# Low halves last in split products, turned maxima ahead of the up product, a re-dealt diffusion, and mask and maxima as rows of the head blocks

## The diff under test

In `three` the product with the input's low part comes last, and in the gate, up and down products it alone waits for that low part. The turn of the maxima stands between the gate and the up product, and ScalarE copies them before its silu. In the first diffusion VectorE computes the weights, ScalarE the y part, and GpSimd starts its weight splits once the diffusion's input is done; in the later ones the parts stand in earlier slots, with ScalarE's two blocks in slots of their own. The bias step is split in two and moved one slot up, and there are six warm products, not eight. The memory tensors of queries and keys have a fourth place of 32 rows that holds mask, ones or maxima, and zeros, cleared by `clear_rows`; the strided loads of the blocks bring 32 rows each, not 24, the mask's and the maxima's own loads are gone, and `place_max` waits for its pair.

```diff
@@ -27,9 +27,14 @@
 NEG = -1.0e30
 GI, GJ = 4, 4
-ROW_MASK = 3 * DH * GJ
-ROW_MAX = ROW_MASK
+ROWS = 3 * DH * GJ
+ROWS_ALL = ROWS + DH * GJ
+ROWS_MASK, ROW_LATE = ROWS + GJ, ROWS + 2 * GJ
+ROWS_MAX = ROW_LATE + 2
 Q_SLOTS, K_SLOTS = ((0, 2), 1), ((0, 1), 2)
 VW = DH + 1
 COLS = 32
@@ -38,7 +43,7 @@
 PBUF = 3
-WARM_PRODUCTS = 8
+WARM_PRODUCTS = 6
 AHEAD = 3
 LAG = 3
@@ -46,7 +51,7 @@
 FINISH = ["lora_a", "lora_b", "key", "value", "x_natural"]
 FINISH_SLOT = {3: "lora_a", 5: "lora_b", 8: "key", 10: "value", 12: "x_natural"}
-SETUP_SLOT = {6: "bias", 9: "setup"}
+SETUP_SLOT = {5: "bias", 8: "setup"}
 DIFFUSE_SLOT, SIDE_SLOT, QUERY_SLOT, NATURAL_SLOT = 14, 16, 18, 20
 SIDE_AHEAD = 6
...
@@ -387,26 +391,41 @@
                     sp.wait_ge(aux_drained, n + 1)
                     sp.dma_start(blockwise(x3_d[TB * f:TB * f + TB]), x3_t[:]).then_inc(x3_stored, 16)
+            def clear_rows():
+                late = slice((NT - 1) * N, B * S)
+                sp.wait_ge(mask_kept, 16)
+                sp.dma_start(k_rows[ROWS:ROWS_MASK].rearrange("q i n -> (q i) n"),
+                             mask_row.rearrange("b s -> (b s)").unsqueeze(0).to_broadcast([GJ * GI, B * S])).then_inc(mask_stored, 16)
+                sp.wait_ge(keys_cleared, 1)
+                zeros = k_blk[0][:].rearrange("p i j s -> p (i j s)").bitcast(F32)
+                sp.dma_start(k_rows[ROWS_MASK:ROWS_ALL].rearrange("q i n -> (q i) n"), zeros[0:(ROWS_ALL - ROWS_MASK) * GI])\
+                    .then_inc(rows_cleared, 16)
+                sp.dma_start(q_rows[ROW_LATE:ROWS_ALL].rearrange("q i n -> (q i) n"), zeros[0:(ROWS_ALL - ROW_LATE) * GI])\
+                    .then_inc(rows_cleared, 16)
+                sp.dma_start(q_rows[ROWS:ROW_LATE, :, late].rearrange("q i n -> (q i) n"), zeros[0:(ROW_LATE - ROWS) * GI, 0:N])\
+                    .then_inc(rows_cleared, 16)
             def load_queries(b):
                 n, tok = b % 2, slice(b * S, b * S + S)
                 sp.wait_ge(rows_stored, rows_count("query", b // TB))
                 if b < 2:
-                    sp.wait_ge(mask_stored, 16)
-                    sp.wait_ge(keys_cleared, b + 1)
                     sp.wait_ge(queries_set, b + 1)
                 else:
                     sp.wait_ge(s_written, GI * (b - 1))
-                sp.dma_start(k_blk[n][ROW_MASK:ROW_MASK + 1].rearrange("p i j s -> p (i j) s").bitcast(F32),
-                             mask_row[b].unsqueeze(0).unsqueeze(0).to_broadcast([1, H, S])).then_inc(keys_loaded[n], 16)
-                sp.dma_start(q_pl[n][0:ROW_MASK].bitcast(F32), q_rows[:, :, tok]).then_inc(keys_loaded[n], 16)
+                sp.dma_start(q_pl[n][0:ROWS].bitcast(F32), q_rows[0:ROWS, :, tok]).then_inc(keys_loaded[n], 16)
             def load_blocks(b):
                 n, tok = b % 2, slice(b * S, b * S + S)
                 sp.wait_ge(rows_stored, rows_count("key", b // TB))
+                if b < 2:
+                    sp.wait_ge(rows_cleared, 16 * 3)
+                    sp.wait_ge(mask_stored, 16)
+                    sp.wait_ge(keys_cleared, b + 1)
                 for j in range(GJ):
-                    sp.dma_start(k_blk[n][j:ROW_MASK:GJ, :, j].bitcast(F32), k_rows[j:ROW_MASK:GJ, :, tok])\
+                    sp.dma_start(k_blk[n][j:ROWS_ALL:GJ, :, j].bitcast(F32), k_rows[j:ROWS_ALL:GJ, :, tok])\
                         .then_inc(keys_loaded[n], 16)
             def load_keys(b):
@@ -415,7 +434,7 @@
             def store_max(b):
                 sp.wait_ge(max_copied, b + 1)
-                sp.dma_start(max_d[:, :, b * S:b * S + S].rearrange("c h s -> (c h) s"), max_rows[b % 2][:])\
+                sp.dma_start(q_rows[ROWS:ROW_LATE, :, b * S:b * S + S].rearrange("q i s -> (q i) s"), max_rows[b % 2][:])\
                     .then_inc(max_stored[b % 2], 16)
             def load_pair(p):
@@ -424,24 +443,20 @@
                 sp.wait_ge(rows_stored, rows_count("key", (p * PAIR + PAIR - 1) // TB))
                 if p >= PBUF:
                     sp.wait_ge(st_written, GI * PAIR * (p - PBUF + 1))
+                if p * PAIR < B - TB:
+                    for stored in max_stored:
+                        sp.wait_ge(stored, 16 * (p + 1))
                 for j in range(GJ):
-                    sp.dma_start(q_blocks[n][j:ROW_MASK:GJ, :, j].bitcast(F32), q_rows[j:ROW_MASK:GJ, :, tok])\
+                    sp.dma_start(q_blocks[n][j:ROWS_ALL:GJ, :, j].bitcast(F32), q_rows[j:ROWS_ALL:GJ, :, tok])\
                         .then_inc(pair_loaded[n], 16)
-                sp.dma_start(k_plain[n][0:ROW_MASK].bitcast(F32), k_rows[:, :, tok]).then_inc(pair_loaded[n], 16)
-            def load_maxima(p):
-                n, tok = p % PBUF, slice(p * PAIR * S, (p + 1) * PAIR * S)
-                for stored in max_stored:
-                    sp.wait_ge(stored, 16 * (p + 1))
-                sp.dma_start(q_blocks[n][ROW_MAX:ROW_MAX + 2].rearrange("p i j n -> p (i j) n").bitcast(F32),
-                             max_d[:, :, tok]).then_inc(max_loaded[n], 16)
+                sp.dma_start(k_plain[n][0:ROWS].bitcast(F32), k_rows[0:ROWS, :, tok]).then_inc(pair_loaded[n], 16)
             def place_max(b):
                 n, half = b // PAIR % PBUF, slice(b % PAIR * S, (b % PAIR + 1) * S)
+                sp.wait_ge(pair_loaded[n], 16 * PAIR_DMAS * (b // PAIR // PBUF + 1))
                 sp.wait_ge(max_copied, b + 1)
-                sp.dma_start(q_blocks[n][ROW_MAX:ROW_MAX + 2, :, :, half].rearrange("p i j n -> p (i j) n").bitcast(F32),
+                sp.dma_start(q_blocks[n][ROW_LATE:ROW_LATE + 2, :, :, half].rearrange("p i j n -> p (i j) n").bitcast(F32),
                              max_rows[b % 2][:]).then_inc(late_max[b - (B - TB)], 16)
             def store_out(p):
@@ -499,7 +514,9 @@
                         load_side(t)
                     if t == 0 and k == 6:
                         sp.wait_ge(mask_ready, 1)
-                        sp.dma_start(mask_row, mask_sb[:]).then_inc(mask_stored, 16)
+                        sp.dma_start(mask_row, mask_sb[:]).then_inc(mask_kept, 16)
+                    if t == 0 and k == SLOTS - 1:
+                        clear_rows()
                     if t > 0 and k == SCORE_SLOT + GI:
                         load_keys(TB * (t - 1) + 2)
                     if t > 0 and k == SCORE_SLOT + 2 * GI:
...
@@ -522,15 +538,12 @@
             load_queries(done)
             load_queries(done + 1)
             load_pair(3)
-            load_maxima(3)
             stores_of("key", NT - 1, 0)
             load_blocks(done)
             load_blocks(done + 1)
             load_pair(4)
-            load_maxima(4)
             store_out(0)
             load_pair(5)
-            load_maxima(5)
             store_out(1)
             load_keys(done + 2)
             load_pair(6)
@@ -551,11 +564,13 @@
         def _(pe):
             mm, turn = nc.tensor.matmul, nc.tensor.transpose
-            def three(dst, w_h, w_l, x_h, x_l, start=True, stop=True):
+            def three(dst, w_h, w_l, x_h, x_l, start=True, stop=True, low=None):
                 mm(dst, w_h, x_h, start=start, stop=False)
-                mm(dst, w_h, x_l, start=False, stop=False)
-                return mm(dst, w_l, x_h, start=False, stop=stop)
+                mm(dst, w_l, x_h, start=False, stop=False)
+                if low is not None:
+                    pe.wait_ge(low[0], low[1])
+                return mm(dst, w_h, x_l, start=False, stop=stop)
             def diffuse(f):
                 pe.wait_ge(dif_ready, f + 1)
...
@@ -631,8 +646,8 @@
                 if t == 0 and c == 0:
                     pe.wait_ge(w_lo_done, 3 * e + 1)
                 wait(pe, silu_done, m - 1)
-                three(g_ps[m % 2][:], w_hi[:, e, 0, chunk], w_lo[:, e, 0, chunk], x1_hi[t % 2][:], x1_lo[t % 2][:])\
-                    .then_inc(g_written, 1)
+                three(g_ps[m % 2][:], w_hi[:, e, 0, chunk], w_lo[:, e, 0, chunk], x1_hi[t % 2][:], x1_lo[t % 2][:],
+                      low=(first_split, 1)).then_inc(g_written, 1)
             def up_product(t, k):
                 e, c = divmod(k, FC)
@@ -640,10 +655,11 @@
                 if c == 0:
                     if t == 0:
                         pe.wait_ge(w_lo_done, 3 * e + 2)
-                    pe.wait_ge(xg_ready, t * NE + e + 1)
+                    pe.wait_ge(xg_rounded, t * NE + e + 1)
                 wait(pe, act_lo_done, m - 2)
                 n = (t * NE + e) % 2
-                three(u_ps[m % 3][:], w_hi[:, e, 1, chunk], w_lo[:, e, 1, chunk], xg_hi[n][:], xg_lo[n][:]).then_inc(u_written, 1)
+                three(u_ps[m % 3][:], w_hi[:, e, 1, chunk], w_lo[:, e, 1, chunk], xg_hi[n][:], xg_lo[n][:],
+                      low=(xg_ready, t * NE + e + 1)).then_inc(u_written, 1)
             def down_product(m):
                 t, k = divmod(m, SLOTS)
@@ -653,16 +669,16 @@
                     pe.wait_ge(w_lo_done, 3 * e + 3)
                 if k == 0:
```

(95 more changed lines are left out.)

## What the kernel has to compute

```python
# 1 diffusion: second differences along both axes, and a reaction term
du = zX * lap_x(x) + zY * lap_y(x) + zR * x * (1 - x)
x = x + du
# 2 experts: 8 gated ones and a shared one, F = 512
g, u = einsum('bsd,edf->ebsf', x, Wg), einsum('bsd,edf->ebsf', x, Wu)
expert_outs = einsum('ebsf,efd->ebsd', silu(g) * u, Wd)
shared = (silu(x @ Sg) * (x @ Su)) @ Sd
x = x + (1 - sg) * einsum('be,ebsd->bsd', probs, expert_outs) + sg * shared
# 3 low rank step of the batch's language
x = x + (x @ A[lang].T) @ Bm[lang].T + emb[lang]
# 4 attention, 16 heads of 8: queries from side, keys and values from x,
#   masked by length, and one more key of each query: its own
q = (side + b_self) @ Wq + bq
k_prev, k_self = (x + b_prev) @ Wk + bk, (side + b_self) @ Wk + bk
weights = softmax(concat([q @ k_prev.T, (q * k_self).sum(-1)]) * SCALE)
x = x + (weights @ values) @ Wo + bo
```

## Where the time went without the edit

| | |
|---|---|
| time, median of 3 | 448.39 us (445.8 to 448.97) |
| the profiled execution: time, span | 448.04 us, 446.3 us |
| TensorE, VectorE, ScalarE, GpSimd busy | 94%, 71%, 61%, 37% |
| mean granted clock of TensorE | 0.992 of full speed |
| granted clock 52 to 54 us, 54 to 56 us | 0.74, 0.50 |
| chain of waits: TensorE, SyncE's queue, VectorE, ScalarE | 79%, 6%, 5%, 3% |
| moved by DMA | 35.92 MB, mean 80 GB/s |
| product L960 on VectorE, 128x512, at 8.70 us | 0.69 us |
| issue of one load of the maxima (L437), at 400.45 us | 0.64 us |
| idle of TensorE, 50 to 52 us | 1.82 of 2.00 us |
| idle of TensorE, 410 to 413 us | 2.83 of 3.00 us |

### Its profile

The page is one execution under the profiler, slowest core; times in us unless marked ns, Lnnn a source line. Parts: engine busy times, 40 slices in busy tenths (PEclk is TensorE's granted clock), DMA queues, the critical chain, the costliest instruction groups (busy, mean ns, idle before and its releaser), DMA issues.

```text
span 446.3 us, 7157 instructions
## 1 busy us (share of the span) xinstructions
PE 418.9 (94%) x2318; PEld 329.1 (74%) x2318; DVE 318.1 (71%) x570; ACT 273.5 (61%) x517; POOL 164.6 (37%) x213
## 2 busy tenths in 40 slices
PE   8898699999999999999999999999999999886995
PEld 3676588887788877777888777878887775665673
DVE  3675857767667888767678888676688875666674
ACT  4677677776575655575765555655665558666582
POOL 2576647668222233232322333223263724112120
PEclk9999899999999999999999999999999999999899
DMA  5333234310034211000232110002493122525431
GB/s 166 120 98 96 71 85 157 109 29 0 1 98 120 72 49 51 1 27 0 94 101 68 53 50 2 26 0 90 113 282 114 44 71 84 173 82 164 137 92 29
DMA packets 50848, 35.92 MB, mean 80 GB/s; under 512 B 4952, under 2 KB 45308, under 8 KB 50812
## 3 DMA queue, kind: packets, MB, share of 16 engines
q1 hardware_dynamic: 50380, 35.37, 27.0%
q10 hardware_dynamic: 432, 0.10, 0.1%
HBM read 25.39 MB, written 10.00 MB: 79 GB/s over the span
## 4 chain that ended last, share of the span: by engine, by line
PE 79%; SPq 6%; DVE 5%; ACT 3%; issue 3%; DMA 3%; POOL 1%; ACTq 0%
PE acc_ps L556 7%; PE acc_ps L557 7%; PE u_ps L556 7%; PE acc_ps L558 7%; PE u_ps L558 7%; PE g_ps L556 7%; PE u_ps L557 7%; PE g_ps L558 7%; PE g_ps L557 7%; PE s_ps L619 3%; SPq L428 2%; PE g_ps L662 2%; DMA k_blk<-k_rows 2%; PE pv_ps L712 2%; SPq L409 2%
## 5 line engine op out<-in xcount | busy, mean ns | idle before, releaser
L821 ACT ACTIVATE act_hi<-u_ps 128x512 fp32r<-128x512 f32 x144 | 86.2, 598 | 89.7 <-DVE u_ps L1056 88.7
L1060 DVE TENSOR_TENSOR act_lo<-u_ps,act_hi 128x512 fp32r<-128x512 f32 x144 | 99.2, 689 | 52.0 <-ACT act_hi L821 48.7
L1056 DVE TENSOR_TENSOR u_ps<-act_p,u_ps 128x512 f32<-128x512 f32 x144 | 99.8, 693 | 33.0 <-ACT act_p L816 29.1
L816 ACT ACTIVATE act_p<-g_ps 128x512 f32<-128x512 f32 x144 | 86.1, 598 | 45.2 <-PE g_ps L558 45.0
L1218 POOL TENSOR_TENSOR xg_lo<-xg,xg_hi 128x512 fp32r<-128x512 f32 x35 | 45.7, 1305 | 136.9 <-ACT xg_hi L827 136.9
L556 PE MATMUL acc_ps<-act_hi,w_split 128*128 128x512 f32 x144 | 60.4, 419 | 2.8 <-DVE act_lo L1060 2.7
L556 PE MATMUL g_ps<-x_hi,w_split 128*128 128x512 f32 x144 | 56.4, 392 | 1.4 <-DVE x_lo L1084 1.4
L556 PE MATMUL u_ps<-xg_hi,w_split 128*128 128x512 f32 x144 | 56.3, 391 | 0.5 <-DVE xg_lo L1088 0.4
L557 PE MATMUL acc_ps<-act_lo,w_split 128*128 128x512 f32 x144 | 56.6, 393 | 0.0
L558 PE MATMUL acc_ps<-act_hi,w_split 128*128 128x512 f32 x144 | 56.3, 391 | 0.0
L558 PE MATMUL g_ps<-x_hi,w_split 128*128 128x512 f32 x144 | 56.2, 390 | 0.0
(11 more groups left out here) (153 smaller groups left out, 643.0 us busy)
## 6 DMA issues: line engine op xcount, KB each, us to landing
q_pl<-q_rows SPq DMA_DIRECT2D x16, 192.0 KB
k_blk<-k_rows SPq DMA_DIRECT2D x64, 48.0 KB
q_blocks<-q_rows SPq DMA_DIRECT2D x32, 96.0 KB
k_plain<-k_rows SPq DMA_DIRECT2D x8, 384.0 KB
w_raw<-in_L_cond_Wg SPq DMA_DIRECT2D x8, 256.0 KB, 2.9
w_raw<-in_L_cond_Wu SPq DMA_DIRECT2D x8, 256.0 KB, 2.7
w_raw<-in_L_cond_Wd SPq DMA_DIRECT2D x8, 256.0 KB, 3.0
q_rows<-rows_hi SPq DMA_DIRECT2D x8, 256.0 KB, 2.9
```

What stands on the lines that cost most here:

```text
L816: activation(act_p[m % 2][:], g_ps[m % 2][:], ACT.Silu).then_inc(silu_done, 1)
L821: activation(act_hi[m % 3][:], u_ps[m % 3][:], ACT.Identity).then_inc(act_hi_done, 1)
L1056: tt(u_ps[m % 3][:], act_p[m % 2][:], u_ps[m % 3][:], ALU.mult).then_inc(prod_done, 1)
L1060: tt(act_lo[m % 3][:], u_ps[m % 3][:], act_hi[m % 3][:].bitcast(F32), ALU.subtract).then_inc(act_lo_done, 1)
```

## Expected

TensorE, busy 94% of the span, was taken to bound the expert stage, so only idle pieces could be won. Terms 3.5 + 3 + 3.5 + 1.5 + 1 made 12.5 us, 12 counted: 436.4 us, range 431 to 442.5.

## On the chip

Change in run time: -3.0%.

The changed kernel takes 435.71 us, median of four executions (434.28 to 436.63), against 448.22 us of the kernel before, median of four. The ratio is 0.9703, with a 95% interval of 0.9661 to 0.9746. The profiled execution took 435.41 us, its span is 433.6 us, and its mean granted clock is 0.988.

The account below looks back on a forecast made before the run.

Parts of the forecast that it names:

- Maxima: Expert stage: the up product covers turn and scalar copy of the maxima that score products waited for, minus 3.5 us.
- Start: First diffusion: work split over VectorE and ScalarE, GpSimd held back, gate product begun on high halves, about 3 us earlier.
- Second diffusion: TensorE's wait ahead of its products: parts a slot earlier, ScalarE's blocks spread, minus 2.5 us, about 1 us from clock.
- Low halves and bias step: Expert stage: low halves last and the shortened bias step take about 1.5 of 2.7 us waited for act_lo.
- The end: SyncE's queue: mask and maxima loads leave, 4.8 us, against place_max's wait, about 2 us, and longer rows; net minus 1 us.
- The way to slower: 36 strided issues grow from 0.8 to 1.06 us, GpSimd's held-back splits leave 4 us of the front's gain: 451 us.

## Review

### Why the prediction was right, and which steps were not

The forecast was 436.4 us and the time is 435.71. The main cause of the gain is in the first tile of experts: TensorE no longer stands idle ahead of the second diffusion's products and for the low halves of the activations, because ScalarE's and VectorE's parts of that diffusion and of the bias step are spread over earlier slots. TensorE had waited there for VectorE, which was busy for all of 48 to 52 us. The tile went from 92.9 to 87.0 us, counted from its first gate product. With this schedule alone put back the kernel took 440.43 us, 4.7 more, and in the profiled execution the tile ended 7.3 us later; less what the lower clock cost, it was then as long as before the change (91.1 and 91.2 us).

- **Maxima, forecast 3.5 us.** Score products' waits of 4.0 us for ScalarE's copy of the turned maxima were to be covered by the up product. Tiles two to four became 3.8 us shorter in all, and with the turn alone put behind the up product they were 3.6 us longer again, with 4.0 us of the wait. Mechanism and size were right.
- **Start, forecast 3 us.** The first gate product came at 11.93 us, not 14.61: 2.7 us. The first diffusion's last sum took 0.69 us where it had taken 1.65 while GpSimd split weights beside it. The Trainium skill, "SBUF — State Buffer", section "SBUF: two separate sides", says that a VectorE operation with two inputs in SBUF and a GpSimd operation that reads SBUF exclude each other on a port pair, the later one blocked for the whole instruction. The trace agrees: the split began at 9.26 us, the sum at 9.43. Which edit gave how much of the start no run shows, as none put the first diffusion back; by the trace the last sum was 1 us shorter and began 1.5 us earlier, and then the six warm products, which TensorE runs ahead of its first real work, held the engine, so that the first diffusion product ran 0.6 us behind that sum. The forecast also counted on the gate product starting on the high halves. That shortened its wait from 1.4 to 0.7 us. With the low halves put back in the middle the first tile ended 0.3 us later, counted from the first diffusion product (89.9 against 89.6 us), so about half of it was left.
- **Second diffusion, forecast 2.5 us and 1 us of clock.** Right in its mechanism, and a little larger. TensorE's waits ahead of diffusion products fell from 3.3 to 0.3 us, and the stretch of the lower clock behind them, about 3.4 us at half (0.62 of full from 52 to 56 us and 0.95 from 56 to 60), is gone, which is worth 1.7.
- **Low halves and bias step, forecast 1.5 of the 2.7 us that TensorE waited for the activations' low halves.** 2.5 us went. But the step gave part of it to the order of the low halves, and this is wrong: with them in the middle again these waits were 0.4 us in all, while with low halves last and the old schedule 1.6 us of them were back. The schedule of diffusion and bias did it. Idle time of TensorE from 20 to 60 us fell from 5.17 to 0.66 us (40 less the 34.83 and 39.34 it was busy), by 4.5 us, and with the 1.7 of the clock that makes 6.2, against 5.9 measured for the first tile; the forecast had 5 for these two steps.
- **The end, forecast 1 us.** It gave 0.3, and the terms in it were larger than was thought, both ways. The issues for mask and maxima, 4.8 us in all, left SyncE's queue as counted. The strided issues, which the forecast feared to be dearer for their third more rows, became cheaper: 0.63 us for 32 rows against 0.80 for 24. Against this, the first `place_max` (the load that puts one batch's maxima into its block) waited 2.9 us for its pair, where 2 us were put down, and the forecast missed that the last batch's key loads stand behind it: TensorE then waited 2.5 us and ran at half its clock for about 6.9 us more. So TensorE waited 2.4 us less for keys in all (2.5 and not 4.9), but had 6.9 us of the lower clock where the kernel before had 3.4, a price of 1.7. With only those key loads issued ahead of `place_max` the kernel took 430.07 us, so that order costs 5.6 us. With the old layout of rows put back instead it took 435.96 us. The new layout with the keys ahead is therefore 5.9 us better than the old layout, and as the change has it the new wait takes all of that; the old layout with the keys ahead was not run.
- **The way to slower** rested on strided issues of 1.06 us each. The queue showed the opposite, 0.63 us.
- **The sum.** The forecast had 3 us for the start, 5 for the first tile's two steps, 3.5 for the maxima and 1 for the end; the trace has 2.7, 5.9, 3.8 and 0.3. That the total came out within 1 us is in part luck: the first tile gave 0.9 and the maxima 0.3 more, the end 0.7 and the start 0.3 less.

On the issues, the Trainium skill, "DMA: Bandwidth & Descriptors", section "Why a DMA increments its semaphore by 16 and not by 1", says that a transfer runs on the largest number of engines up to 16 that divides the outer size of both its sides, and that the issuing sequencer itself writes the rest of the 16. By that rule 24 rows get 12 engines and 32 rows get 16, with nothing left to write. The measured 0.80 and 0.63 us point the same way, and with the old layout put back the issue took 0.78 us again. That this is the reason is not shown: how many engines a transfer used, no run here shows.

### What to carry to other kernels

Where one engine is busy over 90% of the span, add up its idle pieces by what ended them and ask of each which other work could stand in its place: here pieces of 0.4 us, nine times, and one of 2.5 us paid as counted. A transfer queue that runs in program order turns any wait into a wait of everything behind it, so a wait that a change adds is to be followed to the next load that TensorE needs, and such a load is to be put ahead of it: that one exchange of lines was worth 5.6 us. And when an edit far from the end moves the length of the end, look at the granted clock behind TensorE's longest waits before giving the edit a price: the order of the low halves seemed to cost 3.4 us here, and with the wait for keys gone it cost nothing. Warm products can also come to stand in the way when the real work arrives sooner: here for 0.6 us.

### What the runs showed of the hardware

A wait of TensorE can cost more than its length, and the length of the wait alone does not say how much. These are the longest single waits that were looked at, with the time that the granted clock was at its lower level behind them:

| wait of TensorE | where | lower clock behind it, us |
|---|---|---|
| 2.1 us, keys | end, low halves in the middle | 0 |
| 2.3 us, keys | end, turn of the maxima put back | 3.4 |
| 2.5 us, keys | end, the changed kernel | 6.9 |
| 2.5 us, diffusion | first tile, the kernel before | 3.4 |
| 2.6 us, keys | end, old schedule (0.82 and 0.76 from 412 to 420 us) | 3.4 |
| 2.8 us, keys | end, the kernel before | 3.4 |
| 2.9 us, diffusion | first tile, old schedule | 6.9 |
| 3.1 us, keys | end, old layout of rows | 3.4 |

Each row is one execution, and executions of one kernel differ: with the old schedule the mean granted clock went from 0.984 to 0.995 and the time from 443.43 to 438.48 us. The lower clock costs half of its stretch. Together with the wait for keys this gives the length of the end to within 0.4 us, in the four changed kernels in which such a wait came ahead of the last batch (2.1 to 2.6 us).

VectorE's sums of two 128x512 tensors took 0.69 us by themselves and 1.55 to 1.69 us where a GpSimd operation had begun just before: 1.65 us at 9.43 in the first diffusion (GpSimd's began at 9.26), and in the second 1.55 us before the change (at 51.05, GpSimd's at 50.80) and 1.69 us after it (at 43.83, GpSimd's at 43.68).

Issuing a strided load from SyncE mostly took 0.63 us with 32 rows and 0.78 to 0.81 us with 24, in the changed kernel and with its layout of rows put back. One set of four was dearer in either: 3.13 us with 32 rows, 3.75 with 24. More rows were cheaper to issue.
